# State space: the end of two tiles at once on 128 partitions, delta's sum on TensorE, and the last maxima rows ahead of an image's last keys

## The diff under test

In phase 1 the shift row of the last chunk is made before the next image's last keys, its last values come after them, and the last chunk's first scores wait for one keys step less:

```diff
+                    if ch == NQ - 1 and behind is not None:
+                        shift_row(behind, par)
                     dve.wait_ge(sig_done, g + 1)
                     dve.wait_ge(qk_mm, g * 2 + 2)
                     dve.wait_ge(kf_done, g)
...
                         maximum(behind, t)
-                    if ch < NQ - 1:
+                    if ch < NQ - 2:
                         bias_values(ch + 1)
...
+                bias_values(NQ - 1)
...
                         tap(b + 1, *todo.pop(0))
                 if deferred:
-                    keys_values(b + 1, 1 - p, g + 1)
-                if not last:
+                    keys_values(b + 1, 1 - p, g + 1, (j + 1) % 2)
...
+                    if ch == NQ - 1 and behind is not None:
+                        shift(behind, par)
                     act.activation(sg[ch % 2][:, :], st[2 * (ch % 2)][:, :], ACT.Sigmoid, bias=w("bq"))\
...
                     own_queries(ch)
                     if behind is not None and t < 32:
                         score_block(behind, pq, NQ - 1, t)
-                    if ch < NQ - 1:
+                    if ch == NQ - 1:
+                        own_values(ch)
+                    if ch < NQ - 2:
                         own_values(ch + 1)
...
                 pe.wait_ge(mneg_done, g * 2 + 2)
                 if fresh:
-                    pe.wait_ge(kb_done, (b + 1) * NQ + NQ)
+                    pe.wait_ge(kb_done, (b + 1) * NQ + NQ - 1)
...
                         pe.wait_ge(exp_done, g * KT + 4 * u)
+                    if fresh and u == 0:
+                        pe.wait_ge(kb_done, (b + 1) * NQ + NQ)
                     pe.sem_inc(pe_passed, 1)
                     scores(2 * u + 1)
```

```diff
-        sq = sl[0:64, :]
-        lnr = sl[64:128, :]
-        rs = sb("rs", [64, TB])
-        qn = sb("qn", [64, TB])
-        so = sb("so", [64, TB])
-        ot = [sb(f"ot{i}", [64, TB]) for i in range(2)]
+        rs = sb("rs", [P, TB])
+        qn = sb("qn", [P, TB])
+        so = qn
+        ot = [sb(f"ot{i}", [P, TB]) for i in range(2)]
...
+                        if s == 1:
+                            sp.wait_ge(add_done, pair + 2)
+                            for half in range(2):
+                                sp.dma_start(out[b, :, bass.ds((i * 4 + pp * 2 + half) * TB, TB)],
+                                             ot[pp][64 * half:64 * half + 64, :]).then_inc(out_dma[pp], 16)
...
-                if n == 12:
+                if n == 10:
                     pool.wait_ge(dl_done, tau + 1)
                     pool.wait_ge(xc_done, tau + 1)
                     pool.tensor_tensor(du[par][:, :], dl[par][:, :], xc[par][:, :], ALU.mult).then_inc(du_done, 1)
 
-            def post(n, g, s, k):
-                if n == 4:
-                    residual(g, 1 - s, k)
-
-            def residual(g, par, k):
-
-                pool.wait_ge(so_done, g + 1)
-                pool.wait_ge(ures_done, g)
-
-                pool.wait_ge(out_dma[par], k * 16)
-                pool.tensor_tensor(ot[par][:, :], so[:, :], ures[par][:, :], ALU.add).then_inc(add_done, 1)
+            def post(n, s, pair, pp, k):
+                if n == 4 and s == 0:
+                    residual(pair, 1 - pp, k)
+
+            def residual(pair, q, k):
+
+                pool.wait_ge(so_done, pair + 1)
+                pool.wait_ge(ures_done, pair * 2)
+
+                pool.wait_ge(out_dma[q], k * 32)
+                pool.tensor_tensor(ot[q][:, :], so[:, :], ures[q][:, :], ALU.add).then_inc(add_done, 1)
...
-            def prep(n, tau, par, first):
-                if n == 11:
-
-                    dve.wait_ge(rv_done, tau + 1)
-                    dve.wait_ge(l2_done, tau + 1)
-                    if not first:
-                        dve.wait_ge(da_done, (tau - 2) * S + max(DECAY_AT))
-                        dve.wait_ge(du_done, tau - 1)
-                    dve.tensor_tensor(dl[par][:, :], l2[:, :], vbank[:, :], ALU.add).then_inc(dl_done, 1)
-
-            def post(n, g, s):
+            dve.memset(sl[:, :], 0.0).then_inc(ini_v, 1)
+
+            def post(n, g, s, pair):
                 if n == 3:
                     dve.wait_ge(sum_mm, (g + 1) * S)
-                    dve.wait_ge(pc_mm, g)
+                    dve.wait_ge(pc_mm, pair)
                     dve.wait_ge(sz_done, g + 1)
-                    dve.tensor_tensor(yb[:, :], ybank[:, :], sz[s][:, :], ALU.mult).then_inc(yb_done, 1)
-                if n == 12:
-                    dve.wait_ge(rs_done, g + 1)
-                    dve.wait_ge(so_done, g + 1)
-                    dve.scalar_tensor_tensor(qn[:, :], pbank[0:64, :], pbc[:, :], rs[:, :], ALU.add,
-                                             ALU.mult).then_inc(qn_done, 1)
+                    dve.tensor_tensor(yb[s][:, :], ybank[:, :], sz[s][:, :], ALU.mult).then_inc(yb_done, 1)
+
+            def quotient(pair):
+
+                dve.wait_ge(rs_done, pair + 1)
+                dve.wait_ge(add_done, pair)
+                dve.scalar_tensor_tensor(qn[:, :], pbank[:, :], pbc[:, :], rs[:, :], ALU.add,
+                                         ALU.mult).then_inc(qn_done, 1)
...
+                with dve.Fori(0, PAIRS // 2) as i:
+                    for u in range(4):
+                        s, pp = u % 2, u // 2
+                        g, pair = b * TPI + i * 4 + u, b * PAIRS + i * 2 + pp
                         for n in range(K, S):
 
                             step(n, g, s, True)
+                            if n == S - 1 and s == 0:
+                                quotient(pair)
                         for n in range(K):
                             step(n, g + 1, 1 - s, False)
-                            post(n, g, s)
-                            prep(n, g + 2, s, False)
+                            post(n, g, s, pair)
+            quotient(TILES // 2)
```

```diff
-                    if not first:
-                        finish(tau - 2)
+                    if pair is not None:
+                        finish(pair)
...
                     act.copy(bcs[par][0:32, :], ubank[0:32, :]).then_inc(bcs_done, 1)
-
-            def finish(g):
-
-                act.wait_ge(qn_done, g)
-                act.wait_ge(add_done, g)
+                if n == 11:
+                    act.wait_ge(delta_mm, tau + 1)
+                    if not first:
+                        act.wait_ge(du_done, tau - 1)
+                    act.copy(dl[par][:, :], vbank[:, :]).then_inc(dl_done, 1)
+
+            def finish(pair):
+
+                act.wait_ge(qn_done, pair + 1)
                 act.activation(so[:, :], qn[:, :], ACT.Silu, bias=w("lnb"), scale=w("lng")).then_inc(so_done, 1)
 
-            def post(n, g, s):
+            def roots(pair):
+
+                act.wait_ge(var_mm, pair + 1)
+                act.activation(sl[:, :], ubank[:, :], ACT.Ln, bias=w("eps")).then_inc(lnr_done, 1)
+                act.wait_ge(lnr_done, pair + 1)
+                act.wait_ge(qn_done, pair)
+                act.activation(rs[:, :], sl[:, :], ACT.Exp, scale=-0.5).then_inc(rs_done, 1)
+
+            def post(n, g, s, pair, pp):
+                if n == -3 and s == 0:
+                    roots(pair)
                 if n == -2:
 
+                    lo, shift = 64 * s, 2 + s
                     act.wait_ge(u2_done, g * 2 + 2)
-                    act.wait_ge(add_done, g)
-                    act.copy(ures[s][:, :], u2[s][0:64, 2:2 + TB]).then_inc(ures_done, 1)
-                if n == 8:
-                    act.wait_ge(pc_mm, g + 1)
-                    act.wait_ge(var_mm, g)
-                    act.activation(sq, pbank[0:64, :], ACT.Square, bias=pbc[:, :]).then_inc(sq_done, 1)
-                if n == 11:
-                    act.wait_ge(var_mm, g + 1)
-                    act.activation(lnr, pbank[64:128, :], ACT.Ln, bias=w("eps")[64:128, :])\
-                       .then_inc(lnr_done, 1)
-                    act.wait_ge(lnr_done, g + 1)
-                    act.wait_ge(qn_done, g)
-                    act.activation(rs[:, :], lnr, ACT.Exp, scale=-0.5).then_inc(rs_done, 1)
+                    act.wait_ge(add_done, pair)
+                    act.copy(ures[pp][lo:lo + 64, :], u2[s][lo:lo + 64, shift:shift + TB]).then_inc(ures_done, 1)
+                if n == 8 and s == 1:
+                    act.wait_ge(pc_mm, pair + 1)
+                    act.wait_ge(var_mm, pair + 1)
+                    act.activation(sl[:, :], pbank[:, :], ACT.Square, bias=pbc[:, :]).then_inc(sq_done, 1)
 
...
+            def prep(n, tau, par, count, start=False, pair=None):
                 if n == -3:
+                    if pair is not None:
+                        pe.wait_ge(lnr_done, pair + 1)
...
+                if n == 10:
+                    pe.wait_ge(rv_done, tau + 1)
+                    pe.wait_ge(l2_done, tau + 1)
+                    pe.matmul(vbank[:, :], w("ident"), l2[:, :], start=False, stop=True,
```

(142 more changed lines are left out.)

19 lines of the change are left out of this document (9 added, 10 removed), and 2 rows, old and new, of the table LAYOUT.

## The program it belongs to

```python
# phase 1, per image (8 images, 64 channels, 128x128 pooled to N = 64*64 tokens)
x = x.reshape(B, C, 64, 2, 64, 2).mean(axis=(3, 5)); gap = x.mean(axis=(2, 3)); tg = tok(gap * x)
q = tg @ Wq.T + bq;  k = tg @ Wk.T + bk;  xK = sigmoid(q) * k + tg
xQ = tok(Wh @ concat(branch0(x), branch1(x)) + bh)     # depthwise 5 taps, gelu, 1x1
xV = tok(x) @ Wo.T + bo
z = softmax(xQ @ xK.T / 8) @ xV @ Wp.T + bp + xV
u = upsample_bilinear(layernorm(z) * gn + bn)          # 8 x 128*128 tokens x 64
# phase 2: one scan over all tokens of all images, 128 inner channels, 16 states
xh, zz = split(u @ in_proj_w.T);  xc = silu(causal_conv4(xh))
dt, Bm, Cm = split(xc @ x_proj_w.T)
delta = softplus(dt @ dt_proj_w.T + dt_proj_b);  A = -exp(A_log)
h = h * exp(delta * A) + delta * xc * Bm               # per token, per state
y = (sum_n(h * Cm) + xc * D) * silu(zz)
p = (y @ out_proj_w.T) @ proj_w.T + proj_b             # 64 channels
out = silu((p - mean(p)) / sqrt(var(p) + eps) * ln_g + ln_b) + u
```

## Baseline

| | before |
|---|---|
| time, median of 3 | 11116.04 us (11115.11 to 11117.47) |
| the profiled execution | 11117.08 us, span 11115.4 us |
| busy share of the span | PE 93%, DVE 85%, ACT 70%, POOL 72% |
| scans (DVE L1220), mean | 1260 ns x3339 and 1274 ns x770 |
| products with C (POOL L1129), mean | 2358 ns x2054 |
| sums with the unit matrix (PE L1454), mean | 595 ns x8212 |

### Its profile

One profiled execution on the slowest core, in us unless ns is written; L12 is line 12 of the kernel. 1 busy time (PEld: TensorE's weight loads), 2 busy tenths in 40 slices (PEclk: granted clock), 3 DMA queues, 4 the chain that ended last, 5 costly groups with the idle time before them and its releaser, 6 DMA issues.

```text
span 11115.4 us, 157096 instructions
## 1 busy us (share of the span) xinstructions
PE 10334.1 (93%) x35559; PEld 3868.1 (35%) x35559; DVE 9431.7 (85%) x12277; ACT 7792.9 (70%) x12782; POOL 8055.7 (72%) x4698
## 2 busy tenths in 40 slices
PE   5999999999999899999999999999999999999998
PEld 2333333333333333333333333333333333333333
DVE  5555555555555699999999999999999999999999
ACT  2434444344443588888888888888888888888888
POOL 6143141340400499999999999999999999999999
PEclk9999999999999999999999999999999999999999
DMA  2011010010100244454455445445544554454445
GB/s 65 11 26 33 4 33 18 20 33 11 26 3 3 107 194 187 194 198 190 187 198 198 187 191 198 194 186 195 198 190 188 198 197 187 191 198 194 186 195 199
DMA packets 406958, 1503.47 MB, mean 135 GB/s; under 512 B 178322, under 2 KB 178450, under 8 KB 266392
## 3 DMA queue, kind: packets, MB, share of 16 engines
q1 hardware_dynamic: 406680, 1500.00, 35.9%
HBM read 1447.68 MB, written 52.15 MB: 135 GB/s over the span
## 4 chain that ended last, share of the span: by engine, by line
PE 40%; issue 12%; DVE 8%; POOL 6%; DVEq 1%; POOLq 0%; ACT 0%; DMA 0%; SPq 0%; ACTq 0%
PE ybank L1454 20%; PE bbank L1444 5%; DVE h L1220 3%; POOL e L1092 3%; POOL ed L1087 3%; PE ubank L1406 2%; PE pbank L1428 2%; DVE bbank L1199 2%; PE vbank L1402 2%; PE vbank L1410 2%; PE ubank L1412 2%; PE vbank L1403 2%; PE ybank L1452 2%; DVE qn L1189 2%; DVE dl L1178 1%
## 5 line engine op out<-in xcount | busy, mean ns | idle before, releaser
L1129 POOL TENSOR_TENSOR pr<-h,cc 128x1024 f32<-128x1024 f32 x2054 | 4843.2, 2358 | 300.4 <-DVE h L1220 151.7
L1454 PE MATMUL ybank<-pr,m_small 128*128 128x512 f32 x8212 | 3889.3, 595 | 326.0 <-POOL pr L1129 326.0
L1220 DVE TENSOR_TENSOR_SCAN h<-da,h,bbank 128x512 f32<-128x512 f32 x3339 | 4147.6, 1260 | 0.0
L368 DVE TENSOR_REDUCE mpart<-s 128x1 f32<-128x512 f32 x2048 | 1345.6, 686 | 1366.3 <-PE s L688 1360.1
L1344 ACT ACTIVATE da<-dl,a 128x512 f32<-128x512 f32 x3342 | 2284.8, 713 | 239.3 <-DVE dl L1178 229.4
L638 ACT ACTIVATE prob<-st 128x512 f32<-128x512 f32 x2048 | 1102.6, 594 | 1887.5 <-PE st L820 1853.9
L1199 DVE TENSOR_TENSOR bbank<-bbank,du 128x512 f32<-128x512 f32 x3340 | 2240.1, 671 | 7.5 <-PE bbank L1444 4.5
L1454 PEld LDWEIGHTS ybank<-pr,m_small 128*128 128x128 f32 x8212 | 1538.2, 190 | 1671.1 <-issue 1049.7
L297 POOL TENSOR_TENSOR qm<-qf,qh 128x512 bf16<-128x512 f32 x56 | 65.0, 1160 | 2041.5 <-ACT qh L613 2041.3
L1444 PE MATMUL bbank<-bcs,selb 96*128 96x512 bf16 x3341 | 1200.2, 384 | 224.2 <-DVE h L1220 223.5
L711 PE MATMUL ob<-prob,vv 128*64 128x512 f32 x4096 | 1039.4, 610 | 0.0
(11 more groups left out here) (164 smaller groups left out, 12492.4 us busy)
## 6 DMA issues: line engine op xcount, KB each, us to landing
cc<-c_rows SPq DMA_DIRECT2D x1032, 1024.0 KB, 8.2
cc<-c_rows SPq DMA_DIRECT2D x258, 768.0 KB, 12.2
upw<-up SPq DMA_DIRECT2D x260, 256.0 KB, 10.9
xin<-x SPq DMA_DIRECT2D x128, 512.0 KB, 6.6
out<-ot SPq DMA_DIRECT2D x256, 128.0 KB, 2.5
zw<-zn_tokens SPq DMA_DIRECT2D x780, 32.0 KB, 11.1
c_rows<-crows SPq DMA_DIRECT2D x258, 38.0 KB
zn_tokens<-znb SPq DMA_DIRECT2D x64, 128.0 KB, 2.0
```

The costliest lines, as they stand in the source:

```text
L368: dve.tensor_reduce(mpart[:, qb * 8 + kc:qb * 8 + kc + 1], s1[t % 2][:, :], AX.X, ALU.max).then_inc(s1_max, 1)
L1129: pool.tensor_tensor(pr[:, pair, :], h[:, n - 1:n + 1, :], cc[par][:, n - 1:n + 1, :], ALU.mult)\
L1220: dve.tensor_tensor_scan(h[:, n, :], decay, inp, h[:, n, TB - 1:TB], ALU.mult, ALU.add).then_inc(scan_done, 1)
L1454: pe.matmul(ybank[:, :], w("ident"), pr[:, n % 8, :], start=False, stop=(n == S - 1))\
```

## Timing with the edit

The kernel now needs 0.63% more time.

The changed kernel takes 11184.3 us (median of 4 runs, 11183.0 to 11194.0) where the kernel before takes 11115.6 us: ratio 1.0063, 95% interval 1.0051 to 1.0076. The profiled execution took 11194.0 us, the highest of the four; the other three took 11183.0 to 11184.3 us.

What follows compares the result with a forecast made beforehand. The prediction took VectorE to bound the state-space tile: 11116 - 230 (work off VectorE) + 20 (uneven tile) - 20 (attention) = 10886 us, range 10,835 to 10,990.

Steps and rivals of the forecast that it cites:

- VectorE bounds the tile, so what leaves its queue leaves the tile.: State space: VectorE, busy 1993.4 of 2000 us, sets the tile; 0.90 us a tile leaves, 230 us over 256 tiles.
- delta's sum: State-space tile: this sum leaves VectorE's queue, where it took 0.58 us, and should shorten each tile by that.
- half of a normalisation: End of a state-space tile: VectorE's 0.64 us normalisation is paid once in two tiles, saving 0.32 us a tile.
- Attention: Last chunk's scores: with the shift row made ahead of the last keys, most of their wait goes, 20 us over 7 images.
- Strongest way to the other side: State space: delta's TensorE-ScalarE chain before du and the uneven tile cost 1.5 us a tile, about 11,250 us; slower: chance 0.05.
- The 20 us for the uneven tile: State space: TensorE's heavier odd tile holds products or decays back a few tenths of a us at times; 20 us lost.
- The other engines' sums: State-space tile: GpSimd's 26.7 and TensorE's some 26.9 us of work, like ScalarE's, stay below VectorE's 27.67 us.

## Looking back

### Why the prediction was wrong

It forecast 10,886 us, 2% faster; the kernel became 0.6% slower, 11184.3 against 11115.6 us.

**The step that failed: "VectorE bounds the tile, so what leaves its queue leaves the tile."** The change did take 0.58 us (delta's sum) and 0.32 us (half of a normalisation) a tile off VectorE. None of it reached the tile. VectorE was busy for 1993 of 2000 us, but two paths over other engines, each nearly as long as the tile, fed it:

- GpSimd works without rest for 12.2 us from the scan of state 7 to the end of du, the product of delta and xc, which the next tile's first multiplication needs. It had 0.40 us of slack.
- ScalarE's decay for state 8 (decay 8) stands at the end of 17.6 us of TensorE and ScalarE work, which began behind VectorE's scan of state 13. It had no slack: VectorE waited 0.18 us for it in every tile, to be seen only as a scan that starts 0.76 us behind its multiplication where others start 0.58 us behind.

So freed time became waits. With the pairing and attention's part, but delta's sum still on VectorE, it had 0.32 us less and waited 0.44 us for du (11084.5 us, all of the gain from attention). With all of the change but du at its old step it had 0.90 us less and waited 0.94 us for du. In both the wait for decay 8 was gone but for 0.2 us in 70 tiles: that path begins behind VectorE and so shortens with its work. With delta's part alone, and du ahead of the product of states 10 and 11 as in the change, VectorE had 0.58 us less and waited 0.62 us for decay 8 (11124.1 us), since the 17.6 us now began behind that product. All three tiles take 28.6 us on average, as before the change.

Why the pairing brought nothing even with 0.40 us of slack can be worked out from these rows, though moving the normalisation was not tried. Before, it stood beside GpSimd's stretch, 0.64 us in every tile, and could go there without shortening the path through du. The pair's one stands behind du in every second tile and lengthens that path: an estimate of 28.57 - 0.40 + 0.32 = 28.5 us a tile. Measured are 28.3 and 28.9 us in turn with the sum on VectorE, 28.15 and 28.95 us with it on TensorE and du late.

The Trainium skill, Perfetto Trace Analysis, section Identifying the Most-Contended Engine, says to find the bottleneck by occupancy and to improve that engine first. By that rule the choice was VectorE too (99.7% busy), and here the measurement goes against it: what left the busiest engine brought nothing in the state space. The same page's section Optimization Strategy says to look for gaps on that engine and for the semaphore behind each; the 0.18 us gap of every tile is one.

**The main cause of the slowdown is that du, put ahead of the product of states 10 and 11 in GpSimd's order, and the pair's roots lengthened the path to decay 8, and that TensorE's clock fell for short times in the new rhythm.** The state space took 115 us more (29.00 us a tile where it was 28.55), in two parts of like size:

- Undisturbed tiles became 28.6 and 28.96 us in turn, 0.21 us more on average, some 54 us. In GpSimd's fixed order du now comes ahead of the product of states 10 and 11, and TensorE's long run, which ends in decay 8, waits up to 1.0 us for that product. ScalarE waits 2.85 us for delta from TensorE, and the logarithm and exponential of a pair stand ahead of the next tile inputs. With du back at its old step alone the kernel took 11062 to 11077 us in seven of ten runs, against 11184.3 us, and 11187 to 11190 us in three. With the logarithm and exponential cut to 8 columns the tile of 28.96 us fell to 28.6.
- TensorE now idles 1.61 us once every second tile, and behind that its clock fell to 1.2 GHz for 3.41 us 48 times, at 1.1 us a time: another 54 us. Some 7 us remain; the first 20 tiles have drops of their own and took 582.8 us from scan 8 to scan 8 where they took 574.0 before. Filling that idle time with matmuls of zero weight removed every drop, also in a kernel with shorter tiles, but it lengthened every second tile by 0.37 us, so that only 18 us came back (11166.6 us). What a lower clock costs was also seen on one and the same kernel, the one with du at its old step: 11062 to 11077 us at a mean granted clock of 0.997 to 0.998, 11187 to 11190 us at 0.984.

The Trainium skill, TensorE: Matmul & The Clock Gate, section What's actually happening, says that activity is what releases the throttle. The filled kernel agrees: zero drops where there were 48.

That GpSimd's stretch and ScalarE's roots both hold the tile is shown by runs that shortened them. With GpSimd's correction of softplus on 8 columns the undisturbed tiles fell from 28.6 and 28.96 us to 28.04 and 29.0 us, with the roots on 8 columns to 28.6 and 28.6 us; but the drops rose from 48 to 68 and 88, and the times stayed at 11177.9 and 11180.8 us. Both together with the idle time filled gave 10986.3 us, against 11166.6 us with the filler alone.

**Attention: right in kind, too small.** The forecast was 20 us; phase 1 ended 38.9 us earlier. The wait of the last chunk's scores for the shift row fell from 25.7 to 3.1 us over 6 images, 22.6 us, close to the 20 us that were counted for it over 7 images. The granted clock of the stretch from 600 to 3500 us rose from 0.99 to 1.00 as well; how the rest divides was not tested.

**"Strongest way to the other side": near in size, right only in part of the cause.** It named delta's detour over TensorE and ScalarE and the uneven tile, at 1.5 us a tile, and came to about 11,250 us. The whole loss against the forecast is 1.35 us a tile (0.90 not gained, 0.45 lost). But delta's part alone cost nothing clear (11124.1 us, ratio 1.0010, 1.0000 to 1.0019), and neither the product that du now holds up in GpSimd's order nor the clock was thought of; that the sizes lie near each other is in part luck.

**The 20 us for the uneven tile were too few.** The forecast took a few tenths of a us now and then. Every second undisturbed tile was 0.36 us longer, 46 us over 128 pairs, and the drops of the clock came on top.

**The other engines' sums** (GpSimd 26.7, TensorE 26.9 us) were work, not paths. GpSimd's total stayed below VectorE's, yet a stretch of 12.2 us of it had to fit between two points of VectorE's queue, the scan of state 7 and the next tile's first multiplication, which stood 13.8 us apart from start to start.

### What to carry to other kernels

An engine at 99.7% can have neighbours with no slack: before work is taken off it, measure from its own start-to-start times each hole, however small, and for every operand that another engine brings, how long ahead of its use it was done. A slack caps what can be gained from the work that stands beside that path (here 0.40 us beside GpSimd's stretch, against 0.90 us wanted), and work that moves out from beside it comes on top of that path. When a result is moved ahead in an engine's fixed order, ask what it pushes back, and when a gain vanishes, look for waits as long as the time taken away.

### What the runs showed of the hardware

TensorE's granted clock fell from 2.4 to 1.2 GHz for 3.41 us behind an idle time of 1.61 us, in a stretch where TensorE was otherwise 93% busy. Idle times of 1.50 us elsewhere in a tile, in the kernel with delta back on VectorE, brought no drop. Nor does every idle time of 1.6 us bring one: the changed kernel had 48 drops behind 118 of them, and the kernel with delta back on VectorE and the short correction had 3 drops behind 118 of 1.60 us at the same place of the tile. So length alone doesn't decide, and what does stays open. In the changed kernel the drops came 116.1 or 174.1 us apart, two or three pairs of tiles of 58.0 us.

Three kernels with unlike undisturbed tiles came to the same mean tile, by their copies of B and C over 257 tiles: the changed one (48 drops) 29.00 us, the one with the short correction (68 drops) (11153.9 - 3704.3) / 257 = 28.99 us, the one with short roots (88 drops) (11157.8 - 3703.9) / 257 = 29.00 us. Drops took back what the undisturbed tiles had gained: at 1.1, 1.7 and 1.1 us each they come to some 54, 116 and 98 us. Yet the kernel with 3 drops had undisturbed tiles of 27.95 and 28.88 us in turn, as short as these, and kept its gain. What ties the three was not tried.

One kernel can stand on the edge: with du at its old step, seven runs of ten took 11062 to 11077 us and three took 120 us longer, at a lower mean granted clock. A median of three or four runs of such a kernel can land on either level.
